# Attention's value product with the probabilities stationary, and the query bias added outside TensorE

**Trace summary.** The page is one execution under the profiler, slowest core; times in us unless marked ns, Lnnn a source line. Parts: engine busy times, 40 slices in busy tenths (PEclk is TensorE's granted clock), DMA queues, the critical chain, the costliest instruction groups (busy, mean ns, idle before and its releaser), DMA issues.

```text
span 650.7 us, 14081 instructions
## 1 busy us (share of the span) xinstructions
PE 582.6 (90%) x4098; PEld 482.3 (74%) x4099; DVE 442.2 (68%) x976; ACT 282.2 (43%) x629; POOL 364.9 (56%) x419
## 2 busy tenths in 40 slices
PE   7589999999876875999999999999999999997894
PEld 6466766676656765778878888788887888887893
DVE  5568787878874566767666777667776667654576
ACT  3246665656453223344444444444444444442231
POOL 3532434530295664999884893888893860006462
PEclk9779999999987897999999999999999999999797
DMA  9940663766504323456643554446644311103343
GB/s 289 397 162 1 244 231 124 276 242 256 214 34 178 145 74 83 144 154 211 227 149 110 189 168 144 135 133 223 202 160 129 102 63 36 34 18 86 89 127 95
DMA packets 47619, 98.91 MB, mean 152 GB/s; under 512 B 4448, under 2 KB 23520, under 8 KB 47584
## 3 DMA queue, kind: packets, MB, share of 16 engines
q0 software_dynamic: 10976, 47.72, 22.0%
q1 hardware_dynamic: 36192, 50.41, 22.0%
q10 hardware_dynamic: 416, 0.33, 0.2%
HBM read 57.15 MB, written 39.19 MB: 148 GB/s over the span
## 4 chain that ended last, share of the span: by engine, by line
PE 72%; DVE 9%; issue 5%; ACT 4%; another core or an unknown queue 3%; POOL 3%; SPq 2%; DMA 1%; DVEq 1%; ACTq 0%; POOLq 0%
PE ps_s L807 28%; PE ps_o L840 9%; PE ps_o L841 5%; PE ps_s L769 4%; PE ps_t L595 3%; PE ps_t L817 3%; PE ps_o L605 2%; PE ps_s L578 2%; PE ps_s L584 2%; PE ps_t L520 2%; PE ps_t L532 2%; PE ps_s L817 1%; PE ps_x L828 1%; PE ps_x L520 1%
## 5 line engine op out<-in xcount | busy, mean ns | idle before, releaser
L807 PE MATMUL ps_s<-ring,xTh 128*128 (+1 forms) x516 | 153.0, 418 | 1.4 <-DVE xTl L1657 1.4
L807 PEld LDWEIGHTS ps_s<-ring,xTh 128*128 128x128 f32 x516 | 89.0, 190 | 15.1 <-DVE xTl L1657 1.6
L1643 DVE TENSOR_TENSOR ag<-ps_s,up_bias 128x512 f32<-128x512 f32 x129 | 89.1, 690 | 12.3 <-PE ps_s L807 7.5
L840 PE MATMUL ps_o<-ring,hTh 128*128 x258 | 95.8, 409 | 0.8 <-issue 0.8
L1833 POOL TENSOR_TENSOR ring<-stage,ring 128x512 fp32r<-128x512 f32 x76 | 95.7, 1293 | 1.1
L807 PE MATMUL ps_s<-ring,xTl 128*128 (+1 forms) x258 | 80.9, 395 | 0.0
L2045 POOL DMA_INDIRECT gath<-rows_out,idx_out x32 | 31.3, 977 | 76.2 <-DMA rows_out<-y_row 56.2
L841 PE MATMUL ps_o<-ring,hTl 128*128 x258 | 72.2, 280 | 0.0
L1648 DVE TENSOR_TENSOR ag<-ag,ps_s 128x256 f32<-128x256 f32 x129 | 54.3, 421 | 16.1 <-ACT ps_s L1123 0.5
L1123 ACT ACTIVATE ps_s<-ag 128x256 f32<-128x256 f32 x129 | 50.2, 389 | 32.3 <-DVE ag L1643 30.9
L997 ACT ACTIVATE probT<-ps_t 128x512 f32<-128x512 f32 x64 | 37.8, 597 | 45.5 <-PE ps_t L595 45.2
(11 more groups left out here) (250 smaller groups left out, 1241.6 us busy)
## 6 DMA issues: line engine op xcount, KB each, us to landing
rows_in<-y_row SPq DMA_DIRECT2D x8, 3328.0 KB, 12.2
stage<-in_w POOLq DMA_DIRECT2D x12, 1536.0 KB
stage<-in_w POOLq DMA_DIRECT2D x12, 768.0 KB, 5.4
up_bias<-in_bias POOLq DMA_DIRECT2D x12, 768.0 KB, 4.8
xrow<-rows_in SPq DMA_DIRECT2D x43, 128.0 KB, 2.1
rows_out<-y_row SPq DMA_DIRECT2D x43, 128.0 KB, 1.7
c_raw<-in_ctx SPq DMA_DIRECT2D x8, 256.0 KB, 3.3
xn_all<-xn2p SPq DMA_DIRECT2D x8, 256.0 KB
```

Source lines behind the costliest of these rows:

```text
L807: last = pe_.matmul(ps_s[:, i, :], x[:, c, :], weights(place, off + c * 2 * HR + i * 2 * D, 2 * D), start=n == 0, stop=n == 5)
L840: pe_.matmul(ps_o[:, :], hTh[i][:, c, :], weights(place, a, 2 * D), start=i == 0 and c == 0, stop=False)
L1643: vec.tensor_tensor(ag[i][:, :, :].rearrange("p a n -> p (a n)"), ps_s[:, i, :], bias, ALU.add)\
```

**Starting point.**

| | before |
|---|---|
| time, median of 3 | 649.96 us (647.25 to 652.24) |
| profiled execution | 652.57 us, span 650.7 us |
| attention, about | the first 210 us of the span |
| a pair in the steady part, 111.2 to 132.6 us | 21.4 us, in which TensorE is busy 19.88, VectorE 16.88, ScalarE 12.76 us |
| chain that ended last, whole span | TensorE 72%, VectorE 9%, issue 5%, ScalarE 4% |
| longest waits near the attention's end | VectorE 7.54 us up to 208.46 us, ScalarE 4.74 us up to 202.61 us, both with no releaser in the trace; TensorE 3.48 us up to 203.26 us |

**Reference program.**

```python
def _L0_xattn_ref(query, key, value, pad_mask, subsq_mask, Wq, bq, Wk, bk, Wv, bv):
    q = (query @ Wq.T + bq).reshape(n, s, H, d).transpose(0, 2, 1, 3)
    k = (key @ Wk.T + bk).reshape(n, t, H, d).transpose(0, 2, 1, 3)
    v = (value @ Wv.T + bv).reshape(n, t, H, d).transpose(0, 2, 1, 3)
    att = jnp.einsum('bhsd,bhtd->bhst', q, k) / jnp.sqrt(jnp.float32(d))
    att = jnp.where(pad_mask == 0, jnp.float32(-1000000000.0), att)
    att = jnp.where(subsq_mask == 0, jnp.float32(-1000000000.0), att)
    prob = jax.nn.softmax(att, axis=-1)
    out = jnp.einsum('bhst,bhtd->bhsd', prob, v)
    return out.transpose(0, 2, 1, 3).reshape(n, s, e)
...
x = x + _L0_xattn_ref(_layernorm(x, axis=-1), ctx_1024, ctx_1024, ...)
x = x + _L0_ffn_ref(_layernorm(x, axis=-1), ...)
```

**Change tried.** The two sides of the value product are exchanged: the transposed probabilities of a head (128 x 128) are now the stationary side and the head's 17 value columns (16 features and the one) move. The output has the rows in partitions at once, so the copy by ScalarE, the four transposes and the buffer outT go, and VectorE's division reads the product's PSUM bank directly. The bias of the queries is no longer a product: ScalarE adds it, one instruction for each half, while it rounds the queries, and VectorE adds it again when it forms the rest. VectorE's division and residual of the earlier sequence stand earlier in its program.

```diff
@@ -32,9 +32,9 @@
 W1S, W2S = KC * 2 * HS, (HS // P) * D
 SLOT_W = 2 * (W1R + W2R)
-VW = 2 * HD
-ROWS = E + 4
-SHARED_ROW, V_ROW, K_ROW, Q_ROW = E, E + 1, E + 2, E + 3
+VW, OW = HD + 1, 2 * HD
+ROWS = E + 3
+SHARED_ROW, V_ROW, K_ROW = E, E + 1, E + 2
 
 C_ID, C_UP = 0, P
...
@@ -518,12 +516,13 @@
                             for c in range(KC):
                                 last = pe_.matmul(ps[:, r * 256:(r + 1) * 256], w[:, c, cols], t[:, c, :],
-                                                  start=n == 0, stop=False)
+                                                  start=n == 0, stop=s == "q" and n == 5)
                                 n += 1
-                        if s == "k" and first and r == 0:
-                            pe.wait_ge(bias_ready, 1)
-                        last = pe_.matmul(ps[:, r * 256:(r + 1) * 256], bias_tab[:, cols],
-                                          sel_k[:, :] if s == "k" else sel_q[:, :], start=False, stop=True)
+                        if s == "k":
+                            if first and r == 0:
+                                pe.wait_ge(bias_ready, 1)
+                            last = pe_.matmul(ps[:, r * 256:(r + 1) * 256], bias_tab[:, cols], sel_k[:, :],
+                                              start=False, stop=True)
                 else:
                     for b in parts:
@@ -602,16 +601,10 @@
                         pe.wait_ge(normed, batch)
                     for j in range(4):
-                        last = pe_.matmul(ps_o[32 * j:32 * j + VW, g * P:(g + 1) * P], v_sb[par][:, b, 4 * g + j, :],
-                                          probT[:, g, j, :], start=True, stop=True)
+                        h = 4 * g + j
+                        last = pe_.matmul(ps_o[:, h * OW:h * OW + VW], probT[:, g, j, :], v_sb[par][:, b, h, :],
+                                          start=True, stop=True)
                     last.then_inc(pv_done, 1)
-
-            def out_transposes(batch):
-
-                pe.wait_ge(ot_copied, batch + 1)
-                for g in range(4):
-                    last = pe_.transpose(ps_o[:, g * P:(g + 1) * P], outT[:, g * P:(g + 1) * P], ident)
-                last.then_inc(ot_ready, 1)
 
             SPIN = 1
...
@@ -722,7 +713,6 @@
                     values(1, 1 - par, prev, (3,))
                     scores(p, par, 1)
-                    out_transposes(prev)
 
                 cur = p * 2
@@ -736,7 +726,6 @@
                 put("xT", again=first)
                 values(0, par, cur, (3,))
-                out_transposes(cur)
                 put("n")
                 next_scores()
@@ -884,7 +873,6 @@
             values(1, 1, B - 1)
             chunk_ups(0, 1, SH)
-            out_transposes(B - 1)
             router("l", PAIRS - 2, LAST_R + 1, 1, LAST_R + 1)
             chunk_ups(0, 2, SH)
@@ -968,6 +956,7 @@
             sc.dma_start(const[:, 0:P], const_d[:, 0:P]).then_inc(ident_in, 16)
             sc.dma_start(wk_raw[:, :, :], wk_d.rearrange("(c p) n -> p c n", p=P)).then_inc(wk_in, 16)
+            sc.dma_start(bqs[:, :], bq_d).then_inc(q_bias_in, 16)
             sc.wait_ge(ident_in, 16)
             act.activation(ident_b[:, :], ident, ACT.Identity, scale=FILL).then_inc(idents_ready, 1)
@@ -978,8 +967,10 @@
                                    ACT.Identity).then_inc(xb_hi, 1)
                 elif s == "q":
-                    act.activation(q_hi[par][:, :, :], ps[:, :].rearrange("p (r n) -> p r n", r=2), ACT.Identity)\
-                        .then_inc(xb_hi, 1)
+                    for r in range(2):
+                        last = act.activation(q_hi[par][:, r, :], ps[:, r * 256:(r + 1) * 256], ACT.Identity,
+                                              bias=bqs[:, r:r + 1])
+                    last.then_inc(xb_hi, 1)
                 elif s == "k":
                     for a, col in ((0, C_EVEN), (1, C_ODD)):
@@ -996,10 +987,6 @@
                 act.activation(probT[:, g, :, :], ps_t[:, bank, :].rearrange("p (j t) -> p j t", j=4),
                                ACT.Identity).then_inc(pt_copied, 1)
-
-            def out_copy(batch):
-                sc.wait_ge(pv_done, batch * 4 + 4)
-                act.activation(outT[:, :], ps_o[:, :], ACT.Identity).then_inc(ot_copied, 1)
 
             def exp(U, n):
@@ -1023,6 +1010,8 @@
                     act.activation(wvh[:, :, :], wv_raw[:, :, :], ACT.Identity).then_inc(wv_hi, 1)
                     sc.wait_ge(const_in, 16)
+                if s == "q":
+                    sc.wait_ge(q_bias_in, 16)
                 step(s, 0, n, None, True)
             act.activation(upper_b[:, :], const[:, C_UP:C_UP + P], ACT.Identity)
...
@@ -1080,7 +1067,6 @@
                     exp(p * 4, 0)
                     put("q")
-                    out_copy(prev)
                     exp(p * 4 + 1, 1)
                 cur = p * 2
@@ -1088,9 +1074,6 @@
                 prob_copy(cur, 2)
                 prob_copy(cur, 3)
-                if first:
-                    sc.wait_ge(masks_ready, 2)
-                out_copy(cur)
                 put("xT", first)
                 exp(p * 4 + 2, 2)
...
@@ -1250,13 +1232,12 @@
             vec.memset(y_row[:, :], 0.0).then_inc(zero_ready, 1)
             for par in range(2):
-                vec.memset(v_sb[par][:, :, :, HD + 1:VW], 0.0)
                 vec.memset(v_sb[par][:, :, :, HD:HD + 1], 1.0).then_inc(v_ones, 1)
             vec.memset(ones_b[:, :], 1.0)
             def tables():
 
                 ve.wait_ge(const_in, 16)
-                for t, row, n in ((sel_v, V_ROW, P), (sel_s, SHARED_ROW, P), (sel_k, K_ROW, 256), (sel_q, Q_ROW, 256)):
+                for t, row, n in ((sel_v, V_ROW, P), (sel_s, SHARED_ROW, P), (sel_k, K_ROW, 256)):
                     vec.tensor_scalar(t[:, :], const[0:P, C_ROW:C_ROW + 1].broadcast_to([P, n]), float(row), None,
                                       ALU.is_equal)
@@ -1286,8 +1267,10 @@
                                       xTh1[:, :, :].bitcast(f32), ALU.subtract).then_inc(xb_free, 1)
                 elif s == "q":
-                    vec.tensor_tensor(q_lo[par][:, :, :], ps[:, :].rearrange("p (r n) -> p r n", r=2),
-                                      q_hi[par][:, :, :].bitcast(f32), ALU.subtract).then_inc(xb_free, 1)
+                    for r in range(2):
+                        last = vec.scalar_tensor_tensor(q_lo[par][:, r, :], ps[:, r * 256:(r + 1) * 256], bqs[:, r:r + 1],
+                                                        q_hi[par][:, r, :].bitcast(f32), ALU.add, ALU.subtract)
+                    last.then_inc(xb_free, 1)
                 else:
                     for a, col in ((0, C_EVEN), (1, C_ODD)):
...
@@ -1351,8 +1335,8 @@
             def norm(p, b):
 
-                ve.wait_ge(ot_ready, p * 2 + b + 1)
-                o = ps_o[:, :].rearrange("p (h d) -> p h d", d=VW)
+                ve.wait_ge(pv_done, (p * 2 + b) * 4 + 4)
+                o = ps_o[:, :].rearrange("p (h d) -> p h d", d=OW)
                 vec.reciprocal(rden[:, :], o[:, :, HD]).then_inc(nstep, 1)
                 ve.wait_ge(nstep, (p * 2 + b) * 2 + 1)
@@ -1508,13 +1492,12 @@
                         ln1_stats(p + 2)
                     put("q")
+                    norm(p - 1, 1)
                     softmax_max(p * 4 + 2, 2, p * 2 + 1)
-                    norm(p - 1, 1)
+                    residual(p - 1, 1)
                 if isinstance(p, int) and p == PAIRS - 2:
                     choose(1, 0)
                 softmax_add(p * 4 + 2, 2)
-                if not first:
-                    residual(p - 1, 1)
                 softmax_max(p * 4 + 3, 3, p * 2 + 1)
                 softmax_add(p * 4 + 3, 3)
@@ -2060,7 +2043,7 @@
     wq = np.ascontiguousarray(arr("L0_xattn_Wq").T[:, order])
     wk = np.ascontiguousarray(arr("L0_xattn_Wk").T[:, order])
-    bq = arr("L0_xattn_bq")[order]
+    bq = np.ascontiguousarray(arr("L0_xattn_bq")[order].reshape(2, P).T)
     bk = arr("L0_xattn_bk")[order]
     wv = np.ascontiguousarray(arr("L0_xattn_Wv").T)
...
```

More of the change, by code:

```diff
@@ L50, with build @@
 REGIONS = E + 1
-def build(nc, x_d, ctx_d, pad_d, sub_d, wq_d, wk_d, wv_d, bias_d, bst_d, tab_d, ws1_d, ws2_d, w1_d,
+def build(nc, x_d, ctx_d, pad_d, sub_d, wq_d, wk_d, wv_d, bq_d, bias_d, bst_d, tab_d, ws1_d, ws2_d, w1_d,
           w2_d, wr_d, br_d, const_d, out_d):
@@ L153, in build @@
     sel_k = put("sel_k", [P, 256], f32r, low)
-    sel_q = put("sel_q", [P, 256], f32r, low)
+    bqs = put("bqs", [P, 2], f32, low)
     km_hi = [put(f"km_hi{i}", [P, 2, 2, 2, P], f32r, low) for i in range(2)]
@@ L185, in build @@
     xn2T = put("xn2T", [P, KC, 256], f32, pb)
-    outT = put("outT", [P, 4 * P], f32, pb)
     up_bias = put("up_bias", [P, RING, 2 * HR], f32, ub)
@@ L246, in build @@
         "ident_in", "const_in", "x_in", "x_next_in", "x_rest_in", "ctx_in", "wq_in", "wk_in", "wv_in"))
-    bias_in, mask_in, pad_rest_in, zero_out, shared_in = map(sem, (
```

(13 more changed lines are left out.)

**Effect.** About level: a run takes 0.47% more time than it did.

The changed kernel takes 654.25 us (median of 34 runs, 651.65 to 659.39) against 651.35 us for the one before on the same chips (34 runs, 647.25 to 656.05). The ratio is 1.0047, with a 95% interval of 1.0031 to 1.0063: 2.0 to 4.1 us more.

A forecast was written before the change was run, and what follows sets the result against it. TensorE was taken to bound the steady pairs: 3.6 - 1.28 - 0.49 - 0.44 - 0.45, near 0.9 us more each, 4.7 over five; about 0.5 back in the next pair, so likeliest +4, 654 us, range 645.5 to 659.5.

The forecast's parts named there:

- the pair with the expert choice: Pair after the five steady ones, held by VectorE: the earlier division fills a wait and gives back about 0.5 us.
- the experts: From the pair with the expert choice to the experts GpSimd and VectorE lead, and the shift is carried through.
- The price of a group: Value product on TensorE: 0.81 us like the router's product, against 0.35; 0.45 us more, 3.6 us for eight groups.
- end of the first sequence: wait for the copy, transposes: From last value group to next scores, 1.63 us shrinks to about 0.8; against the 3.6 it gives back 1.28.
- transposes of the other sequence: In a pair's other sequence these transposes wait for nothing; removing them gives 0.49 us.
- queries' bias products and the gaps at them: On TensorE, two query bias products save 0.12 us each and some semaphore gaps about 0.2; 0.44 in the sum.
- a wait for ScalarE's copy, filled by a longer group: In a steady pair, TensorE's waits for ScalarE's copies absorb about 0.45 us of the longer value groups.
- The way to the other side: Attention's end: 3.48 us copy stall goes, VectorE waits shrink, ScalarE paces more pairs; near 645 us. Over 1% faster: 0.12.

**Why the prediction was right, and which terms were off.**

The forecast was 654 us, 4 us more than before, within 1%. Measured were 654.25 us against 651.35, a ratio of 1.0047 (1.0031 to 1.0063), about 3 us more. The direction and the size are right, and the mechanism was right in the steady pairs. The size is in part luck: the five steady pairs gave 1.2 us and not 4.7, and most of the rest came from two places of which the forecast said otherwise, the pair with the expert choice and the experts.

**The main cause.** The attention is bound by TensorE's order of work, and there the exchange of sides costs slightly more than it frees. A group of four heads' value products took 0.35 us of TensorE with four narrow stationary tiles side by side, and takes 0.81 us with four full 128 x 128 tiles, eight groups for a pair of sequences. Copy, transposes, the queries' bias products and smaller gaps give nearly all of that back, and a pair takes 21.60 us where it took 21.36. That is 0.24 us more for each of five steady pairs, 1.2 us. The pair with the expert choice takes 21.90 us where it took 21.15, 0.75 more. Another 1.2 us come from the untouched experts, where 36 tiles take 269.69 us against 268.48. Together 3.2 us, where 3.1 were measured and the interval is 2.0 to 4.1. But this sum is of one execution of each kernel, and other differences stand beside it: one tile ahead of the 36 takes 10.58 us against 8.47, and the next paragraph has another. So the parts are shown, and that they make up the whole is not.

**A rival that was not tried** is TensorE's clock. Over whole executions the mean granted clock of the changed kernel is 0.953 (36 executions), and 0.957 for the kernel before (25 executions). With the value product alone changed it is 0.955 (10), with the bias alone 0.958 (10). Among the changed kernel's executions one with a clock lower by 0.001 is longer by about 0.4 us, so by this estimate the difference could be worth up to 2 us. The two sets of executions were not taken side by side, so this stays an open rival for a part of the 3.1 us. The five steady pairs of both profiled ones ran at the full clock, so their 1.2 us do not hang on it.

**That TensorE sets the pace** of the steady pairs is shown. With the value product issued twice the kernel took 741.23 us, 87 more than the changed one. With copy and transposes left out of the kernel before it took 645.52 us against 650.51, and a pair 20.12 us in place of 21.36.

**The price of a group** was read from the router's product, which has the same shape, and came out to the hundredth: 0.81 us. The Trainium skill, "TensorE: Matmul & The Clock Gate", section "LDWEIGHTS (loading the stationary operand)", says that the time of a load goes by its columns and not by its rows. The trace agrees in the direction: the loads in front of this product have a mean of 192 ns with 128 columns and 108 ns with 32. The Trainium skill, "TensorEngine Tiling (Array Packing)", section "When to Use Tiling", recommends for a moving side of 32 columns just the form of the kernel before, swapped and packed four times; the 0.35 against 0.81 us agree for the product by itself.

**The freed terms**, from start to start on TensorE in one pair, forecast and then measured:

| term, us for a pair | forecast | measured |
|---|---|---|
| longer value groups (forecast 0.45 x 8, measured 0.46 x 8) | +3.6 | +3.7 |
| end of the first sequence: wait for the copy, transposes | -1.28 | -1.28 |
| transposes of the other sequence | -0.49 | -0.42 |
| queries' bias products and the gaps at them | -0.44 | -0.57 |
| a wait for ScalarE's copy, filled by a longer group | -0.45 | -0.37 |
| gap between the transposes of the probabilities and the group behind them | none | -0.73 |
| the instruction behind a group, and rounding | none | -0.1 |
| all | +0.9 | +0.24 |

**The term that was missing** is the gap in front of the value groups. Before, the transposes in front of a value group took 0.53 to 0.59 us up to the group's start; after, 0.43 to 0.50. Seven such places in a pair give 0.73 us. The trace before held room for it: TensorE's loads sat idle 9.6 us in front of the value product over eight pairs, 7.2 of them put down to issue, and 0.1 us after. Why a longer group closes that gap was not tried. So the five pairs cost 1.2 us and not the forecast 4.7.

**The pair with the expert choice** was forecast to give back 0.5 us, because VectorE's earlier division would fill a wait. It lost 0.75 us instead. VectorE is busy 18.99 of 21.90 us there (18.72 of 21.10 before), and TensorE now waits 0.71 us for VectorE's subtraction in front of the scores (before it waited 0.72 us for ScalarE's copy there). No run had the new order alone, so what the earlier division does by itself is not shown.

**The term that came in from outside** is the experts' loop, of which the prediction said that it would only be shifted. VectorE waits 0.70 us in place of 0.60 at the head of most two-tile turns. The timing of the attention is not the cause. With the kernel before and only one of VectorE's opening memsets cut into thirteen, the pairs kept their 21.36 us, the wait became 0.70 us, the 36 tiles took 269.40 us, and the kernel was slower by a ratio of 1.0034 (1.0004 to 1.0064). With ScalarE's program lengthened in the same manner by eight instructions the wait stayed 0.60 us and the 36 tiles 268.59. So where VectorE's loop lies in its program is part of the price of an edit ahead of it. In the changed kernel it lies 8 instructions further on than before, and with the value product issued twice, which leaves VectorE's program as in the changed kernel, wait and tiles are 0.70 and 269.68 us again. The Trainium skill, "Advanced Engine Details and Errata", section "ISA Cache", describes an engine's instruction store of two lines of 256 instructions each, by which a loop's position could matter. No run here shows those lines. The wait does not simply grow with the shift: it was 0.59 us at 2 instructions (value product alone changed), 0.82 at 4 (copy and transposes left out), 0.70 at 6 (bias alone changed), at 8 and at 12.

**The two halves apart.** The value product alone gave 653.11 us against 650.51, a ratio of 1.0049 (1.0008 to 1.0090), with pairs of about 21.83 us, one of 23.42 at a lowered clock, and an expert loop as before (268.78 us). The bias alone gave 654.29 us, a ratio of 1.0075 (1.0036 to 1.0115), though its pairs shrank to 21.23 us. Of that loss, 2.4 us are in the 36 tiles (270.91 us). With the pairs' gain of 0.6 us taken off and 1.0 us added for the tile with the router's weights, that explains about 2.8 us, and the interval is 2.3 to 7.5. The wait at the turns is 0.70 us as in the changed kernel, so why the tiles take 1.2 us more than there stays open. In the pairs the halves nearly add up, 0.47 more and 0.13 less, 0.34 together, against 0.24 more; in the whole kernel they do not.

**The way to the other side**, that stalls at the attention's end would shrink and bring 645 us, did not come. TensorE's wait of 3.48 us for ScalarE's copy is gone, but VectorE then waited 3.20 and 5.24 us and ScalarE 9.99 us with no releaser in the trace, the router step behind them came at 212.60 us where it had come at 210.30, and TensorE waited 4.29 us for that step, where it had waited 1.87. What the waits with no releaser are for was not tried. From the router's product of the pair with the expert choice to the first expert tile it is 81.2 us in both kernels, so there the shift was carried through, as forecast.

**What to carry to other kernels.**

Price a swapped matmul by the product of the same shape that the trace already has, from start to start, and look at the idle time in front of it too: here a longer group took up 0.73 us of such gaps in a pair. The product took the same 0.81 us with 12 and with 17 moving columns, so in this kernel the few moving columns did not set its price, and going without four transposes and a copy gave back about what the packed narrow form had saved. When a change in one stage alters the time by a few tenths of a per cent, look at the loops that were not touched before explaining it: here instructions added at the start of an engine's program altered what each later turn cost. And compare the granted clock of all executions, not of the profiled one alone.

**What the runs showed of the hardware.**

- TensorE's granted clock fell while TensorE had no gap. With the value product issued twice it was 1.00 for 92 to 98 us, 0.50 for 98.6 to 101.9 us (the lower level, 1.2 GHz) and 1.00 again from 102 us, with TensorE busy in all of these windows; in the 3.5 us before the fall it had mostly done products of 17 moving columns. The mask products behind it took 1.80 us to the next start in place of 0.96. A pair took 32 us, where the changed kernel's 21.6 and the added work make 21.6 + 8 x 0.90 = 28.8.
- The same happened once in a steady pair with the value product alone changed: behind four value groups the mask products took 1.7 us in place of 0.96, and that pair 23.42 us in place of 21.8. The profiled execution of the changed kernel shows no such pair. But at 185.6 us its clock fell in the same way, behind four value groups in a row and TensorE busy 4.00 of the 4.00 us before:

```profile
181.55 3.64 PE L605 MATMUL ps_o<-v_sb,probT 128*128 128x17 f32 x32
185.51 1.78 PE L577 MATMUL ps_s<-mask_b,ident_b 128*128 128x512 bf16 x4
```

- The clock also falls with narrow groups, but there behind gaps: in the nine falls between 60 and 212 us of the five kernels that have them, TensorE was busy at most 2.6 of the 4.0 us before. In the kernel before with ScalarE's activation cut it was 2.56 of the 4.00 us before a fall at 169.7 us, and that pair, the one with the expert choice, took 22.44 us in place of 21.15.
- A turn of VectorE's loop in the experts had a wait of 0.59, 0.60, 0.70 or 0.82 us by kernel, the same within 0.01 us in four of five of a kernel's middle turns, and the same in two kernels whose loop lies in the same place.
- One unchanged instruction of VectorE ahead of that loop (top<-ex) took 0.34 us before, 1.47 in the changed kernel, 1.53 and 1.54 in its two halves, and 0.56 to 0.63 in the other four. With the value product issued twice, where VectorE's program is that of the changed kernel, it took 0.62; the cause is open.
- Adding a bias on the way out of PSUM in two halves costs the engines that do it: ScalarE 2 x 469 ns in place of 588, VectorE 2 x 479 ns in place of 667, against the 0.12 us that each product took on TensorE. In the steady pairs both engines had the room.
